# One product of 192 columns for the three bf16 parts of a tile in the last sweep of a graph kernel

### What is the reference?

```python
x_i = feature[dst]
x_j = feature[src]
h = jnp.concatenate([x_i, x_j - x_i], axis=-1) @ W.T + b
h = (h - mean) * jax.lax.rsqrt(var + BN_EPS) * gamma + beta   # over all edges
h = jnp.where(h >= 0, h, 0.3 * h)
summed = jax.ops.segment_sum(h, dst, num_segments=N)
summed / jnp.maximum(counts, 1.0)[:, None]
```

### What was edited?

The sweep's two f32 tiles and its bf16 tile become one tile `parts` with three planes. The messages are loaded into plane 1 and shifted in place; the leaky result goes to plane 0, its rest to plane 1, and the last part into the upper halves of plane 2. One product for each tile of edges moves the upper halves of all three planes, 3 x 64 = 192 columns. PSUM accumulators, ScalarE's copies and the node sums are three times as wide, and the relation stage adds the three parts for each group. To make room, tiles that only earlier stages use move to a context that is closed ahead of the sweep, `counts`, `scale_b` and `shift_b` are reserved earlier, and `end_rev` takes the place of `src_f` in the set-up stage, with one wait for it.

```diff
-        end_rev = sb(c, "end_rev", [QH, 2 * QT * P])
+        end_rev = src_f[:].rearrange("q h w -> q (h w)")
...
+                dve.wait_ge(t_ev, 12)
                 V.tensor_tensor_scan(end_rev[:], same[:].rearrange("q t e -> q (t e)"),
...
-        sums = sb(stat_ctx, "f_sums", [P, NB, D])
+        edge_ctx.close()
+        stat_ctx = ExitStack()
+        sums = sb(stat_ctx, "f_sums", [P, NB, 3 * D])
         with ExitStack() as c:
             seg = sb(c, "f_seg", [P, SWEEP_SLOTS, QT, P], bf16)
-            hid = sb(c, "f_hid", [P, SWEEP_SLOTS, QT * D])
-            moved = sb(c, "f_moved", [P, SWEEP_SLOTS, QT * D])
-            act_h = sb(c, "f_act", [P, SWEEP_SLOTS, QT * D])
-
-            low_part = sb(c, "f_low", [P, SWEEP_SLOTS, QT * D], bf16)
-            taken = sb(c, "f_taken", [P, SWEEP_SLOTS, D])
-            acc = [pb(c, f"f_acc{k}", [P, D]) for k in range(SWEEP_SLOTS)]
+            parts = sb(c, "f_parts", [P, SWEEP_SLOTS, 3, QT * D])
+            taken = sb(c, "f_taken", [P, SWEEP_SLOTS, 3 * D])
+            acc = [pb(c, f"f_acc{k}", [P, 3 * D]) for k in range(SWEEP_SLOTS)]
...
+            halves = parts[:].rearrange("p s m w -> p (s m w)").bitcast(bf16).rearrange(
+                "p (s m w two) -> p s m w two", s=SWEEP_SLOTS, m=3, two=2)
+
+            def upper_half(m, k):
+                return halves[:, k, m, :, 1]
...
-                        sp.dma_start(hid[:, k, :], in_b[n]).then_inc(loaded[k], 16)
+                        sp.dma_start(parts[:, k, 1, :], in_b[n]).then_inc(loaded[k], 16)
...
-                        TT(moved[:, k, :].rearrange("p (j d) -> p j d", d=D), hid[:, k, :].rearrange("p (j d) -> p j d", d=D),
-                           shift_b[:, None, :].to_broadcast([P, QT, D]), ALU.add).then_inc(moved_ready, 1)
+                        here = parts[:, k, 1, :].rearrange("p (j d) -> p j d", d=D)
+                        TT(here, here, shift_b[:, None, :].to_broadcast([P, QT, D]), ALU.add).then_inc(moved_ready, 1)
...
-                        V.scalar_tensor_tensor(act_h[:, k, :], moved[:, k, :], SLOPE, moved[:, k, :], ALU.mult, ALU.max).then_inc(leaky_ready, 1)
+                        V.scalar_tensor_tensor(parts[:, k, 0, :], parts[:, k, 1, :], SLOPE, parts[:, k, 1, :], ALU.mult, ALU.max).then_inc(leaky_ready, 1)
...
-                        TT(moved[:, k, :], act_h[:, k, :], upper_half(act_h, k), ALU.subtract).then_inc(rest_ready, 1)
+                        TT(parts[:, k, 1, :], parts[:, k, 0, :], upper_half(0, k), ALU.subtract).then_inc(rest_ready, 1)
...
-                        TT(low_part[:, k, :], moved[:, k, :], upper_half(moved, k), ALU.subtract).then_inc(low_ready, 1)
+                        TT(upper_half(2, k), parts[:, k, 1, :], upper_half(1, k), ALU.subtract).then_inc(low_ready, 1)
...
-                        parts = (upper_half_at(act_h, slot), upper_half_at(moved, slot),
-                                 low_part[:, bass.ds(slot, 1), :].rearrange("p z w -> p (z w)"))
+                        held = halves[:, bass.ds(slot, 1), :, :, 1].rearrange("p z m w -> p (z m) w")
                         for u in range(QT):
-                            for m, part in enumerate(parts):
-                                last = nc.tensor.matmul(acc[k][:], seg[:, k, u, :], part[:, u * D:(u + 1) * D],
-                                                        start=u == 0 and m == 0, stop=u == QT - 1 and m == 2)
+                            last = nc.tensor.matmul(acc[k][:], seg[:, k, u, :], held[:, :, u * D:(u + 1) * D],
+                                                    start=u == 0, stop=u == QT - 1)
...
-                        TT(y[:], rows_of_group(sums, g), of_group(inv, g, D), ALU.mult).then_inc(taken, 1)
-                        dve.wait_ge(taken, g + 1)
+                        part = [rows_of_group(sums, g)[:, :, m * D:(m + 1) * D] for m in range(3)]
+                        TT(y[:], part[0], part[1], ALU.add).then_inc(taken, 1)
+                        dve.wait_ge(taken, 3 * g + 1)
+                        TT(y[:], y[:], part[2], ALU.add).then_inc(taken, 1)
+                        dve.wait_ge(taken, 3 * g + 2)
+                        TT(y[:], y[:], of_group(inv, g, D), ALU.mult).then_inc(taken, 1)
+                        dve.wait_ge(taken, 3 * g + 3)
```

More of the change, by code:

```diff
@@ L112, in gnn_kernel @@
         X = sb(root, "X", [P, NB, D])
[L113 to L116, removed]
         node_f = sb(root, "node_f", [P, NB])
-        h16 = sb(root, "h16", [P, NB, 16])
         first_dst = sb(root, "first_dst", [P, 2 * QT], i32)
@@ L124, in gnn_kernel @@
         dinv = sb(root, "dinv", [P, NB])
-        edge_dst = sb(root, "edge_dst", [P, NT])
         item_base = sb(root, "item_base", [P, NI])
@@ L166, in gnn_kernel @@
         bias_sgn = sb(root, "bias_sgn", [1, D])
-        lhs65 = sb(root, "lhs65", [D + 1, 2, GROUP * P])
-        lhs33 = sb(root, "lhs33", [33, 2, GROUP * P])
+        counts = sb(root, "counts", [P, NB, 2 * R])
+        scale_b = sb(root, "scale_b", [P, D])
+        shift_b = sb(root, "shift_b", [P, D])
+        edge_ctx = root.enter_context(ExitStack())
+        src_idx = sb(edge_ctx, "src_idx", [P, NT + 2 * QT], i32)
+        weight = sb(edge_ctx, "weight", [P, NT])
+        seg_end_first = sb(edge_ctx, "seg_end_first", [P, NT])
+        etype = sb(edge_ctx, "etype", [P, NT])
+        h16 = sb(edge_ctx, "h16", [P, NB, 16])
+        edge_dst = sb(edge_ctx, "edge_dst", [P, NT])
+        lhs65 = sb(edge_ctx, "lhs65", [D + 1, 2, GROUP * P])
+        lhs33 = sb(edge_ctx, "lhs33", [33, 2, GROUP * P])
         zeroed_weights = [w_first[:], w2a[:], lhs33[:]]
@@ L829, in gnn_kernel @@
         edges_ctx.close()
[L830 to L835, removed]
+        item_dst = sb(edge_ctx, "item_dst", [P, NI, QT])
+        w2_blocks = sb(edge_ctx, "w2_blocks", [GROUP * 16 + 1, GROUP, 32])
+        w3_pairs = sb(edge_ctx, "w3_pairs", [P, 2, P])
+        b3_pair = sb(edge_ctx, "b3_pair", [P, 1])
+        lw_pair = sb(edge_ctx, "lw_pair", [P, 2, D])
+        w_qp_pair = sb(edge_ctx, "w_qp_pair", [P, 2, 2, D])
         spread_weights = [w2_blocks, w3_pairs, lw_pair, w_qp_pair]
@@ L846, in weight_blocks @@
                     [(w_qp_pair[D * a:D * (a + 1), :, a, :], w_qp[:].rearrange("i (z o) -> i z o", z=2)) for a in range(2)])
-        counts = sb(root, "counts", [P, NB, 2 * R])
         def rows_of(dram_ap):
@@ L1509, in gnn_kernel @@
         sums_ctx.close()
-        stat_ctx = ExitStack()
-        scale_b = sb(stat_ctx, "scale_b", [P, D])
-        shift_b = sb(stat_ctx, "shift_b", [P, D])
         with ExitStack() as c:
```

### What does the profiler show before the change?

One profiled execution on the slowest core, in us unless ns is written; L12 is line 12 of the kernel. 1 busy time (PEld: TensorE's weight loads), 2 busy tenths in 40 slices (PEclk: granted clock), 3 DMA queues, 4 the chain that ended last, 5 costly groups with the idle time before them and its releaser, 6 DMA issues. The chain is left out here.

```text
span 12272.0 us, 187916 instructions
## 1 busy us (share of the span) xinstructions
PE 7297.8 (59%) x35906; PEld 5687.9 (46%) x35907; DVE 5361.9 (44%) x19201; ACT 1794.6 (15%) x7568; POOL 8061.8 (66%) x8488
## 2 busy tenths in 40 slices
PE   4555555687777755555554444444666666677666
PEld 3555555555555555555554444443222322455543
DVE  6333333677777622222242222224444444444469
ACT  2212121111111111111110000001000000000023
POOL 5777777677777677777747777776777777311124
PEclk6555555677777755555556666665666556555569
DMA  3111111100000000000011111112333433333310
GB/s 79 33 32 33 32 33 32 15 7 7 7 7 7 11 13 13 13 13 13 13 22 26 26 26 26 26 26 55 118 116 117 118 116 118 112 102 102 101 40 8
DMA packets 560151, 556.48 MB, mean 45 GB/s; under 512 B 250345, under 2 KB 328765, under 8 KB 560080
## 3 DMA queue, kind: packets, MB, share of 16 engines
q0 software_dynamic: 258432, 170.62, 8.7%
q1 hardware_dynamic: 252302, 302.48, 7.7%
q10 hardware_dynamic: 49346, 82.57, 2.1%
HBM read 353.90 MB, written 201.10 MB: 45 GB/s over the span
## 5 line engine op out<-in xcount | busy, mean ns | idle before, releaser
L911 POOL DMA_INDIRECT p4msg<-table,p4idx x1563 | 1501.0, 960 | 588.2 <-issue 476.1
L911 POOL DMA_INDIRECT p2msg<-table16b,p2idx x1563 | 1500.4, 960 | 514.6 <-issue 475.4
L911 POOL DMA_INDIRECT p3msg<-table,p3idx x1563 | 1488.7, 952 | 530.2 <-issue 476.0
L911 POOL DMA_INDIRECT p1msg<-table,p1idx x1563 | 1495.5, 957 | 502.7 <-issue 476.1
L1552 POOL DMA_INDIRECT e_msg<-table_q,e_idx x1563 | 1497.6, 958 | 487.2 <-issue 476.0
L1022 PE MATMUL p1acc<-p1msg,p1hot 128*128 x4736 | 1047.2, 389 | 953.7 <-ACT p1msg L933 813.2
L1022 PE MATMUL p3acc<-p3msg,p3hot 128*128 x4736 | 1050.0, 402 | 940.5 <-ACT p3msg L933 940.5
L1022 PE MATMUL p4acc<-p4msg,p4hot 128*128 x4736 | 936.0, 384 | 1064.8 <-ACT p4msg L936 1063.5
L1022 PEld LDWEIGHTS p1acc<-p1msg,p1hot 128*128 128x128 f32 x4736 | 1024.7, 331 | 976.8 <-issue 976.8
L1022 PEld LDWEIGHTS p3acc<-p3msg,p3hot 128*128 128x128 f32 x4736 | 1024.7, 331 | 966.2 <-issue 966.2
L1022 PEld LDWEIGHTS p4acc<-p4msg,p4hot 128*128 128x128 f32 x4736 | 890.3, 292 | 1110.5 <-issue 1110.5
(11 more groups left out here) (458 smaller groups left out, 11247.7 us busy)
## 6 DMA issues: line engine op xcount, KB each, us to landing
segment_matrices<-e_seg SPq DMA_DIRECT2D x294, 256.0 KB, 2.2
f_seg<-segment_matrices ACTq DMA_DIRECT2D x294, 256.0 KB, 3.5
node_at_edge<-p1zeros SPq DMA_DIRECT2D x196, 256.0 KB
at_edge<-node_at_edge SPq DMA_DIRECT2D x196, 256.0 KB
messages<-hid SPq DMA_DIRECT2D x196, 256.0 KB, 2.3
f_hid<-messages SPq DMA_DIRECT2D x196, 256.0 KB
p1msg<-table,p1idx POOLq DMA_INDIRECT x1563
p2msg<-table16b,p2idx POOLq DMA_INDIRECT x1563
```

Source lines behind the costliest of these rows:

```text
L911: nc.gpsimd.indirect_dma_start(msg[:, k, u, 0:gathered], None, table, bass.IndirectOffsetOnAxis(idx[:, k, u:u + 1], 0)).then_inc(gathered_ ...
```

### How fast was the old version?

| | us |
|---|---|
| median of three runs | 12262.73 |
| lowest, highest | 12260.93, 12297.08 |
| the profiled execution's own time | 12273.92 |
| its span | 12272.0 |
| PE busy | 7297.8 |
| PEld (weight load) busy | 5687.9 |
| DVE busy | 5361.9 |
| ACT busy | 1794.6 |
| POOL busy | 8061.8 |

### Did it help?

Faster: a run takes 4.5% less time than it did.

| | before | after |
|---|---|---|
| median | 12261.83 us | 11711.03 us |
| lowest, highest | 12253.85, 12297.08 | 11705.54, 11754.11 |
| runs | 4 | 4 |

The ratio is 0.9553, with a 95% interval of 0.9524 to 0.9583: 551 us less. The first fence is the page of the kernel after, cut to its busy times and two rows of the 40 slices.

What follows compares the result with a forecast made beforehand. The prediction took TensorE's pairs of weight load and product to pace the last sweep: 12263 - 461 (sweep) + 30 (relation-stage additions) + 8 (start and fill) gives 11840 us, range 11730 to 12020.

Steps and rivals of the forecast that it cites:

- TensorE sets the pace of the sweep, with 24 pairs of 124 ns an item: Last sweep over the edges: 4.30 us an item, 2.97 of it pairs of weight load and 64-column product; 294 items 1264 us.
- A pair with 192 columns costs 175 ns, and the whole idle time of 1.33 us an item comes on top: Sweep on TensorE: 8 pairs make 1.40 us an item, 2.73 us with the idle part.
- the 803 forecast: Sweep length after the change: 294 items of 2.73 us are 803 us, 461 us less.
- the 15 ns: Sweep pairs: 175 ns taken for each, where 192 columns at 1.2 GHz are 160 ns, as loads mostly hide.
- The clock: TensorE in the sweep: granted clock 0.50, the 1.2 GHz level; if it rises, 90 us are added to the gain.
- The idle time of 1.33 us an item stays: TensorE's weight loads in the sweep: idle up to 8.5 us once in seven items, at the register loads; the change keeps it.
- Loads mostly hide behind products: From relation products of 384 columns: 204 ns each, against 263 without overlap; if nothing hides, about 210 us of gain go.
- The relation stage grows by 30 us: Two more VectorE operations of 448 elements for each of 14 groups, 0.6 to 1.5 us each: 17 to 42 us.
- Transfers could hold the sweep at 102 GB/s: Strongest way to the other side: queues already at full speed, sweep keeps its length, 12305 us; chance of slower 0.03.
- VectorE, with some 520 us of work in the sweep, stays below TensorE: Sweep: VectorE, busy 122.47 of 300 us before, stays below the 803 us, as do GpSimd's wider additions and ScalarE's copies.
- the start and the larger fill: The wait at the start and the larger fill cost a few us more, 8 us in the sum.

### Why was the prediction wrong?

The main cause of the measured 551 us: the sweep was paced by the number of pairs of weight load and product, not by columns, and the change leaves 8 pairs for each item instead of 24. With the product of a tile taken apart into three again, and all else of the change kept, the kernel took 12315.75 us and not 11711.03; with two products a tile it took 12009.1. Over these three kernels the sweep lasted 686.3, 984.8 and 1286.5 us, 0.127 us for each pair that was added.

The prediction was 11840 us in a range of 11730 to 12020. The direction and the mechanism held, and the time fell 19 us below the range. Step by step:

- *TensorE sets the pace of the sweep, with 24 pairs of 124 ns an item.* Right. The sweep took 1258 us against the 1264 worked out.
- *A pair with 192 columns costs 175 ns, and the whole idle time of 1.33 us an item comes on top.* This is the step that failed. It makes 2.73 us an item; measured were 2.33 (686.3 us for 294 items), and the sweep ended 117 us below the 803 forecast. If the idle time is kept at 1.32 us, the pair costs 127 ns and not 175: 48 ns over 2352 pairs are 113 us.
- *Where the 117 us lie.* The estimate took the clock of before, 0.50, at which 192 columns are 160 ns, and added 15 ns for what a load might not hide. In the changed kernel the products at a granted clock of 0.50 were 158 ns apart (18 in 2.85 us), so the 15 ns were not there. The idle time had two parts, the pause once in seven items and a gap of 0.24 us between items. Beside products of 158 ns the loads ran without that gap: three items in the slow beginning of a burst took 3.70 us, three times the 1.24 us of a later one at full clock. An estimate from these rows gives 35 us to the 15 ns and about 60 to the gaps.
- *The clock.* The prediction took 0.50 ("if the clock rises, 90 us are added"), and it rose to 0.72 in the sweep. That was worth little: one burst of 56 products took 8.46 us at 0.66 and another 8.45 us at 0.84, and all but the first two of the 42 bursts took 8.45 to 8.49 us. Had it stayed at 0.50, 56 products of 158 ns would be 8.85 us, some 20 us more over 42 bursts, by estimate; no run has 192 columns at 0.50 throughout.
- *What sets the price of a pair.* The rows before had the hint: at 64 columns a pair took 124 ns where its columns at 1.2 GHz need 53, so that price was a floor under which columns hide. That it is one is shown by the kernel that moved only 64 of the 192 columns: at a clock of 0.50 it took 11709.25 us, and its sweep the same 686.3 us. Why the floor is 124 to 127 ns, with loads of 102 to 105 ns, is open.
- *The idle time of 1.33 us an item stays.* In the sum it does: what the three kernels leave when their pairs are taken off is 387 us, 1.32 us an item. That the pauses are mostly the register loads was shown by making those twice, 292 us more in the sweep, 7.0 us a turn against pauses of 7.2 to 8.5 us.
- *Loads mostly hide behind products.* Right at a clock of 0.50, where 192 columns are longer than a load. At full clock the pair (0.99 us for eight) is longer than its columns, 80 ns. The Trainium skill, page "TensorE: Matmul & The Clock Gate", section "Back-to-back issue gap", says that the spacing in a stream of loads and products is set by both together. The trace agrees in that neither the columns nor the load alone give the spacing, but not with the page's figure of about 81 ns at 128 columns: 127 ns a pair were measured with 64 columns and with a mix of 128 and 64, at a clock of 0.50, and 124 ns with 192 columns at full clock. The section "LDWEIGHTS (loading the stationary operand)" gives a load as its columns over 1.2, 107 ns for 128; the medians of the trace are 102 to 105 ns.
- *The relation stage grows by 30 us.* 19 us. Two operations of 448 elements for each of 14 groups cost 0.62 us each. Long durations belong to a place in the group and not to an operation (the second took 1.41 us on average and 1.48 before), and the change added no long one.
- *Transfers could hold the sweep at 102 GB/s.* They did not: the sweep moved 187 GB/s, and VectorE's waits for messages fell from 415.3 us of 700 to 118.5 of 600.
- *VectorE, with some 520 us of work in the sweep, stays below TensorE.* It did, but its four operations of a batch took 763 to 805 ns each where they had taken 679 to 692, 607 us of the 686 in all. Why they became longer was not tried. GpSimd's additions, 235 us, and ScalarE's copies, 94 us, stayed below too.

The sum with measured terms is 12262 - 572 + 19 = 11709 us, against 11711.03; it leaves about 2 us for the start and the larger fill, for which the prediction had added 8.

### What carries over to other kernels?

Where a stream of small products pairs each with a weight load, find the price of a pair from the trace and compare it with what its columns cost: as long as the columns are below it, more columns in the same product are free, and the gain of merging is the pairs removed times that price. Where the columns come out a little above it, compare over a whole item, gap included, as longer products can cover gaps that short ones left bare: here eight products of 158 ns, 1.26 us, stand against 1.24 us for eight short pairs and their gap. If the granted clock may move, work out what it could be worth before it goes into the sum: here little. Then look at what the pairs had covered: VectorE is busy for 80% of the shortened sweep, and in a turn of seven items the pause that is mostly register loads (7.2 or 8.5 us) is about as long as the burst of products (8.5 us).

### What did the runs show that was not expected?

- The sweep was 686.3 us long with 192 columns at a granted clock of 0.72 and 686.3 us with 64 columns at 0.50, and within the changed kernel a burst of 56 products took 8.46 us at 0.66 and 8.45 us at 0.84.
- With 192 columns in one product for each tile the granted clock was 0.72; with the same 192 columns split into 128 and 64 it was 0.50, over 600 us of the sweep in either case. These runs do not say why.
- A register load on TensorE costs about 0.5 us (292 us for 42 turns of 14 more), and next to nothing else of TensorE ran in the pauses that hold these loads: in 8.20 us between two bursts it was busy for 0.06 us. The 42 turns have 7.2 to 8.5 us of pause each, which makes up nearly all of the 345 us in which its product side stood idle in the sweep.
